# Graph attention: queries computed earlier in the loop, one product group and the carried row moved

## The edit

On TensorE, `queries(i + 2)` moves from the end of iteration i to the place between `expand_q(i + 1, 0)` and `add_tiles(i - 1, 0)`. The matmul of the carried row becomes a step of its own, `add_carried`, behind `list_transposes(i)`. VectorE takes the last product group behind `weigh`, and `query_low` moves to the end of its iteration; ScalarE's `query_high` moves behind `run_starts`. The list of SyncE, with the loads, is as before.

```diff
             query_low(0)
+            query_low(1)
             for i in range(BLOCKS + 1):
                 if i < BLOCKS:
                     product(i, 0)
@@ vector
                     product(i, 1)
-                if i < LAST:
-                    query_low(i + 1)
                 if i > 0:
                     exponents(i - 1)
                 if i < BLOCKS:
-                    for g in range(2, len(groups_of(i))):
-                        product(i, g)
+                    product(i, 2)
                 if i > 0:
                     weigh(i - 1)
+                if i < LAST:
+                    product(i, 3)
                 if i > 1:
                     carry(i - 1)
+                if i < LAST - 1:
+                    query_low(i + 2)
                 if i < BLOCKS:
                     run_maxima(i)
@@ scalar
             query_high(0)
+            query_high(1)
             for i in range(BLOCKS + 1):
                 if i < LAST:
-                    query_high(i + 1)
                     turned(i + 1)
                 if i > 0:
                     exponentials(i - 1)
                 if i < LAST:
                     run_starts(i + 1)
+                if i < LAST - 1:
+                    query_high(i + 2)
                 if i < BLOCKS:
                     one_hots(i)
@@ tensor, add_tiles
-                if half == 0:
-                    return
+                if half == 1 and i == 0:
+                    last.then_inc(agg_done, 1)
+
+            def add_carried(i):
                 if i > 0:
                     pe.wait_ge(carried_got, i)
-                    last = nc.tensor.matmul(sum_ps[:, :], carry_hot[0:1, :], carried[0:1, :], start=False, stop=True)
-                last.then_inc(agg_done, 1)
+                    nc.tensor.matmul(sum_ps[:, :], carry_hot[0:1, :], carried[0:1, :], start=False, stop=True
+                                     ).then_inc(agg_done, 1)
@@ tensor, the loop
             queries(0)
+            queries(1)
             expand_q(0, 0)
             expand_q(0, 1)
-            queries(1)
...
                 if i < LAST:
                     expand_q(i + 1, 0)
+                if i < LAST - 1:
+                    queries(i + 2)
                 if i > 0:
                     add_tiles(i - 1, 0)
...
                 if i < LAST:
                     list_transposes(i)
+                if i > 0:
+                    add_carried(i - 1)
                 if i < LAST:
                     expand_q(i + 1, 1)
-                if i < LAST - 1:
-                    queries(i + 2)
```

## What the kernel has to compute

```python
h = jnp.maximum(_layernorm(x, axis=-1), 0.0)
# _L0_gnn_ref, rows = dst (sorted), cols = src
q = (h @ Wq + bq).reshape(n, HD, HEADS) * scaling
k = (h @ Wk + bk).reshape(n, HD, HEADS)
v = (h @ Wv + bv).reshape(n, HD, HEADS)
s = jnp.einsum('edh,edh->eh', q[rows], k[cols])
m = jax.ops.segment_max(s, rows, num_segments=n)
e = jnp.exp(s - m[rows])
z = jax.ops.segment_sum(e, rows, num_segments=n)
attn = e / z[rows]
out = jax.ops.segment_sum(attn[:, None, :] * v[cols], rows, num_segments=n)
x = x + out.reshape(n, -1) @ Wo + bo
...
```

## Where the time went without the edit

| | value |
|---|---|
| time, median of 3 | 6452.04 us |
| the profiled execution's own time, and its span | 6449.24 us, 6447.7 us |
| PE busy | 4676.4 us (73%) |
| DVE busy | 3241.2 us (50%) |
| POOL busy | 3180.0 us (49%) |
| ACT busy | 2231.3 us (35%) |
| PE busy from 800 to 1600 us (in `attend`) | 654.38 of 800 us |
| DVE busy from 800 to 1600 us | 619.95 of 800 us |

### Its profile

How to read it: one execution, slowest core, us unless ns; L and a number is a source line. 1 busy time by engine, 2 the same in 40 slices (tenths; PEclk the granted TensorE clock), 3 DMA queues, 4 the chain that set the end, 5 groups by cost and what they waited for, 6 DMA issues and landing times. The chain is left out here.

```text
span 6447.7 us, 61070 instructions
## 1 busy us (share of the span) xinstructions
PE 4676.4 (73%) x18703; PEld 3554.9 (55%) x18703; DVE 3241.2 (50%) x6711; ACT 2231.3 (35%) x4592; POOL 3180.0 (49%) x3351
## 2 busy tenths in 40 slices
PE   7678888788888788889999999454454455454554
PEld 5455666556666566668888888333333333333333
DVE  7577777777777777744554554222122122122122
ACT  5455555555555555455555555000000000000000
POOL 0266666666666666500000000566666666666666
PEclk9788888888788887889999999766676676677677
DMA  7677667667666766644545545333333333333333
GB/s 227 211 216 213 209 212 216 212 207 215 214 211 209 216 213 210 196 158 193 196 193 194 195 192 193 122 104 104 107 105 103 107 106 103 105 107 104 102 109 98
DMA packets 412236, 1081.36 MB, mean 168 GB/s; under 512 B 75045, under 2 KB 192862, under 8 KB 386820
## 3 DMA queue, kind: packets, MB, share of 16 engines
q0 software_dynamic: 213872, 657.55, 34.9%
q1 hardware_dynamic: 198036, 419.88, 18.0%
HBM read 788.01 MB, written 289.13 MB: 167 GB/s over the span
## 5 line engine op out<-in xcount | busy, mean ns | idle before, releaser
L1512 POOL DMA_INDIRECT msg_in<-msg_rows,msg_idx x1661 | 1594.1, 960 | 2115.0 <-POOLq L1113 1336.3
L844 POOL DMA_INDIRECT kvg<-kv_rows,src_idx x1661 | 1572.8, 947 | 1028.1 <-issue 498.2
L1574 PE MATMUL sum_ps_c<-msg_in,hot 128*128 128x256 f32 x3322 | 1121.4, 492 | 1193.7 <-DMA msg_in<-msg_rows,msg_idx 621.4
L1574 PEld LDWEIGHTS sum_ps_c<-msg_in,hot 128*128 128x128 f32 x3322 | 817.7, 251 | 1493.1 <-issue 1271.5
L1047 PE MATMUL sum_ps<-kvg,onehot 128*128 128x264 f32 x3322 | 1004.8, 473 | 145.9 <-issue 94.3
L1530 DVE SCALAR_TENSOR_TENSOR result<-sums_c,x_in 128x256 f32<-128x256 f32 x119 | 50.3, 422 | 1880.3 <-ACT sums_c L1562 1643.2
L1047 PEld LDWEIGHTS sum_ps<-kvg,onehot 128*128 128x128 f32 x3322 | 785.2, 240 | 346.5 <-issue 173.1
L1562 ACT COPY sums_c<-sum_ps_c 128x256 f32<-128x256 f32 x119 | 44.3, 373 | 2341.8 <-remote 2014.7
L1037 PE MATMUL qe_ps<-q_win,onehotT 128*128 128x256 f32 x3322 | 625.0, 332 | 259.3 <-DVE kvg L868 143.1
L1037 PEld LDWEIGHTS qe_ps<-q_win,onehotT 128*128 128x128 f32 x3322 | 509.8, 223 | 389.9 <-issue 348.1
L1409 PE MATMUL big_ps<-w_hi,h_hi 128*128 128x512 f32 x1568 | 664.0, 423 | 0.0
(11 more groups left out here) (200 smaller groups left out, 4985.1 us busy)
## 6 DMA issues: line engine op xcount, KB each, us to landing
msg_rows<-msg SPq DMA_DIRECT2D x196, 1024.0 KB, 3.9
local_wide<-local_rows SPq DMA_DIRECT2D x119, 448.0 KB
kvg<-kv_rows,src_idx POOLq DMA_INDIRECT x1661
msg_in<-msg_rows,msg_idx POOLq DMA_INDIRECT x1661
kv_rows<-kv_two SPq DMA_DIRECT2D x48, 512.0 KB, 3.1
agg_rows<-sums SPq DMA_DIRECT2D x119, 132.0 KB
hT_win<-hT_rows SPq DMA_DIRECT2D x119, 128.0 KB
x_in<-x_rows SPq DMA_DIRECT2D x119, 128.0 KB
```

The lines of the kernel that those rows point to most:

```text
L844: pool.indirect_dma_start(out=kv[u][:, t, 0:2 * D], out_offset=None, in_=kv_rows, in_offset=bass.IndirectOffsetOnAxis(ap=src_idx[:, i, t:t ...
L1512: pool.indirect_dma_start(out=msg[u][:, t, :], out_offset=None, in_=msg_rows, in_offset=bass.IndirectOffsetOnAxis(ap=msg_idx[:, i, t:t + 1 ...
L1574: last = nc.tensor.matmul(sum_ps[u][:, :], hot[u][:, t, :], msg[u][:, t, :], start=t == 0, stop=t == B - 1 and isinstance(i, int) and i == 0)
```

## A guess before measuring

A loop through VectorE and TensorE was taken to bound each attention block: adding 2.75 us later, less 0.64 (carried row) and 0.7 (clock), leaves 1.4 us a block, 167 us in all, about 6615 us; range 6410 to 6740.

## On the chip

Run time went up by 2.0%.

The changed kernel takes 6578.09 us (median of 8 runs, 6566.34 to 6594.7) against 6452.5 us of the kernel before on the same chip: ratio 1.0196, 95% interval 1.0184 to 1.0208, that is 126 us slower. The span of its profiled execution is 6580.5 us.

What follows compares the result with a forecast made beforehand.

Steps and rivals of the forecast that it cites:

- The main cause: Attention stage, TensorE: hT_win's load stays issued behind the border scans, so moved queries wait and the adding begins 2.75 us later.
- The landing: SyncE's load of hT_win, issued 4.78 us after the scans begin (2011.79), was read as landing near 2016.5.
- the moment at which the queries would want the window: TensorE in the attention block: queries want hT_win about 1 us after its load is issued.
- The length of the queries: TensorE in the attention block: queries take 1.76 us, running to 11.25 us after the scans' start.
- where the time comes back: TensorE's granted clock, 0.82 in the attention stage, was expected to rise with longer idling and give back some 0.7 us.
- The gain of the carried row: Its matmul leaves the place between the adding and the list transposes on TensorE, saving 0.64 us a block.
- The bound of the stage: Attention stage: neither VectorE nor GpSimd sets the pace; a loop of scans, back transposes, exponents, weighing, adding, list transposes does.
- the other side of the forecast: If hT_win lands within 2 us of issue, queries fit TensorE's gap, 0.64 us less some 0.1 kept: 6390 us; faster 0.21.
- the delay: The adding on TensorE begins at 11.25 us after the scans' start instead of 8.5 us, 2.75 us later.

## Review

### Why the prediction was right, and which of its steps failed

**The main cause, forecast and shown.** The change made TensorE want the window of node features (`hT_win`) in the middle of the block, while SyncE still issued its load 4.28 us after the border scans (the step of VectorE from which a block is counted here), behind the 448 KB load of `local_wide`. The changed kernel waits 157.3 us for that load, over 119 blocks, with the adding of the weighted tiles queued behind it. With nothing but that load issued one block earlier, the ratio to the kernel before falls from 1.0196 to 1.0012; with it only put ahead of `local_wide`, to 1.0015; with the queries put back in their old place, to 0.9998. These three ran on another chip, each against the kernel before on that chip. So the 126 us come of the late load together with the queries that now want it early, and at most some 0.2% is left for the new order itself.

**The landing was sized well.** The forecast read it off the DMA rate of the kernel before, which stands at 317 to 395 GB/s from 1.2 to 5.7 us after the window's load was issued, and put the start of the queries at about 9.5 us after the scans. Measured: 9.12 us on average. Less good was the moment at which the queries would want the window, 1 us after the load's issue: with the load in time they started 7.18 us after the scans, which is 2.8 us after the issue of the kernel before (4.38).

**The length of the queries was too small.** 1.75 us was taken from a block where TensorE ran at its full clock. In a block of the changed kernel that waited 2.85 us for the load it stood at the lower level, a granted clock of 0.50 (1.2 GHz): there the two groups took 2.07 + 1.22 us, against 1.14 + 0.69 us at 1.00 (2.4 GHz) in the next block. On average it is 2.97 us from the queries' start to the adding (2.17 us where the load was in time), which so began 12.09 us after the scans and not 11.25.

**The step that failed: where the time comes back.** The forecast had 0.7 us a block return through a rising clock. The granted clock fell instead, from 0.82 to 0.76 over 1000 to 2500 us. The wait for the load is only a part of that fall, as the clock is 0.79 in the same stretch with the load a block earlier, and 0.81 with the queries put back (both on the other chip). In one block of the changed kernel, after a wait of 2.85 us for the load, the queries stood at 0.50; in the next, after one of 0.35 us, at 1.00. This agrees with the Trainium skill, "TensorE: Matmul & The Clock Gate", section "Part 1: The HAM clock gate", by which the clock is throttled by default and activity releases it. What came back is 1.84 us a block, and its source is another: from the start of the adding to the copy of the sums it took 12.01 us before and 10.17 us after. In the kernel before, the copy came 2.3 to 2.9 us after the end of the series of gathers in each of 71 blocks, so the adding, which began before, had slack: it needs only 9.0 to 10.4 us until the copy, as the 31 of 68 blocks of the changed kernel show in which the copy came more than 3.2 us after the series. The late load first used up that slack.

**The gain of the carried row was too large.** Taking its matmul out from between the adding and the list transposes was to give 0.64 us a block. In the kernel before the scans follow the copy of the sums by 0.12 us; in the changed one they come 0.25 us ahead of it on average (0.56 us ahead, as a rule, in the 31 blocks whose copy is not tied to the end of the gathers, and 0.03 us after it, as a rule, in the other 37). That is 0.37 us.

Together: the adding starts 3.39 us later (forecast 2.75), 1.84 us come back in the slack (0.7, from the clock) and 0.37 us by the carried row (0.64), which leaves 1.18 us a block, 20.83 to 22.01 (forecast 1.4). 119 such blocks are 140 us; 126 us were measured, so the stretch from 1000 to 2500 us loses somewhat more than the rest.

**The bound of the stage was named wrongly.** The forecast said that neither VectorE nor GpSimd sets the pace, and saw the block as a loop over VectorE and TensorE. But the series of gathers that GpSimd issues takes 17.2 us of it. With 12 gathers a block instead of 14, and all the other work as it was, the kernel before takes 6179.07 us instead of 6453.84 us on a third chip, 2.4 us less for each of 115 blocks, and two gathers take 2.5 us to issue. And where the second gather of a series came late by itself, so that the series took 18.4 us, the block of the kernel before took 21.62 us instead of 20.65. GpSimd's wait of 3.4 to 3.7 us between two blocks' gathers is a part of that loop: with the load a block early it is 17.2 us from the first gather's start to the end of the last one's issue, a median of 2.96 us until the adding's result comes through and 0.72 us to the next gather. Why the adding's result waits for the end of the series stays open.

**So the other side of the forecast fell too.** It had 6390 us for a load that is in time, with the 0.64 us of the carried row as the gain. With the load in time the change was worth nothing (ratio 1.0012), though the adding began only 0.25 us later than with the queries put back (9.35 against 9.10 us after the scans, where 0.1 us had been allowed). The carried row and product group alone were worth nothing either (0.9998). What they shorten lies ahead of the gathers' end, where there is slack.

The forecast of 6615 us was 37 us too high. Its main mechanism was right, the late load with the adding behind it. That the number came so near is in part luck: the delay was put 0.64 us too small, what comes back in all 0.87 us too small (1.34 us against 2.21) and for a wrong reason, and the two nearly cancel.

### What to carry to other kernels

When a step moves ahead in one engine's program, look at what issues its inputs: a load that had most of a block of slack can become the step that all wait for, and its place behind a larger load in the same queue can count for as much as the moment of its issue. Before a loop is shortened on one engine, compare the block's length over many blocks with the start of each step: where the block stays as it is while the start of a step wanders by 2 us, something else sets its length, and shortening what lies before that gains nothing. Cutting the number of repeats of the suspected step (here 14 gathers to 12) tests it in one run, with its issue and its traffic together.

### What the runs showed of the hardware

Call a block held when the copy of the sums comes within 3.2 us of the end of the gathers' series, and free when it comes later. In the held blocks of the kernels with 14 gathers the results of the adding and of the list transposes reached ScalarE, VectorE and GpSimd 2.3 to 3.2 us after the end of the gathers' series, though no wait in the program ties these steps to the gathers then in flight. The results of the queries were not held: in a held block they were done at 2024.46 and ScalarE took them at 2024.50, in the midst of a series that ran to 2035.46. In free blocks of the changed kernel the scans start 0.56 us before the copy of the sums (2015.68 and 2016.24), in the order of the program; in held blocks they start 0.03 us after it (2037.97 and 2038.00), so two results that are made one after the other come through at one moment. GpSimd follows the copy by 0.72 us in both. With 12 gathers instead of 14 the copy came 9.0 us after the start of the adding in the kernel before, and not 12.0 us, so the wait shrinks with the gathers. Whether it sits in TensorE's reads, in its signals or in the traffic of the DMA engines wasn't tried, nor whether the issue or the bytes of the gathers do it.

The granted clock of the rows doesn't tell the adding's length by itself: in the changed kernel the copy of one adding, over whose records the granted clock was 0.69, came 10.3 us after its start, and the copy of the next, in a stretch at 1.00, came 13.6 us after its start, as it was held.
